# Part of the last block's first MLP layer moved between the units of a factorised interaction kernel, with another split of the pairs

**Trace summary.** The page is one execution under the profiler, slowest core; times in us unless marked ns, Lnnn a source line. Parts: engine busy times, 40 slices in busy tenths (PEclk is TensorE's granted clock), DMA queues, the critical chain, the costliest instruction groups (busy, mean ns, idle before and its releaser), DMA issues.

```text
span 1169.6 us, 24368 instructions
## 1 busy us (share of the span) xinstructions
PE 1152.0 (98%) x6020; PEld 448.4 (38%) x6020; DVE 1048.0 (90%) x952; ACT 1057.4 (90%) x8277; POOL 769.0 (66%) x1014
## 2 busy tenths in 40 slices
PE   7999999999999999999999999999999999999999
PEld 2433333433433344333444343433343434433333
DVE  7889999999879999999989899999997989989960
ACT  1299999999899999999989999999989999999971
POOL 8888885555555655688765555577775555557850
DMA  7142222222222224222222222222222222211100
GB/s 215 39 146 74 76 75 66 70 71 71 68 66 73 62 60 134 68 62 70 71 60 73 62 68 58 69 67 78 63 65 66 64 64 70 61 51 51 60 6 1
DMA packets 66470, 81.60 MB, mean 70 GB/s; under 512 B 15084, under 2 KB 41964, under 8 KB 66072
## 3 DMA queue, kind: packets, MB, share of 16 engines
q1 hardware_dynamic: 46736, 59.94, 16.9%
q0 software_dynamic: 19456, 19.96, 7.5%
q10 hardware_dynamic: 136, 0.14, 0.0%
HBM read 79.97 MB, written 0.01 MB: 68 GB/s over the span
## 4 chain that ended last, share of the span: by engine, by line
PE 89%; POOL 5%; DVE 3%; issue 2%; DMA 1%; ACT 0%; DVEq 0%; POOLq 0%
PE u_ps L1081 28%; PE u_ps L1085 28%; PE z_ps L1111 15%; PE turn_ps L1143 7%; POOL rows L977 3%; PE turn_ps L1043 3%; PE u_ps L1075 3%; PE turn_ps L1153 2%; PE u_ps L1143 2%; POOL zb L986 1%; DVE zb L1260 1%; DVE fprod L1252 1%; DVE rprod_V L1243 1%; PE turn_ps L1129 1%; DMA rows<-in_tbl,ids_all 1%
## 5 line engine op out<-in xcount | busy, mean ns | idle before, releaser
L1315 ACT ACTIVATE rprod_A<-rprod_A 128x64 f32<-128x64 f32 x4064 | 972.0, 243 | 21.3 <-DVE rprod_A L1238 12.5
L977 POOL DMA_INDIRECT rows<-in_tbl,ids_all x608 | 576.5, 948 | 314.4 <-PE u_ps L1081 107.7
L1315 ACT ACTIVATION_READ_ACCUMULATOR rprod_A<-rprod_A 128x1 f32 x4064 | 771.2, 190 | 0.0
L1252 DVE TENSOR_TENSOR fprod<-u_ps,x 128x1024 f32<-128x1024 f32 x380 | 456.5, 1215 | 25.2 <-PE u_ps L1085 24.6
L1085 PE MATMUL u_ps<-x,wf_ring 64*128 64x512 f32 x1520 | 396.7, 606 | 3.0 <-DVE rprod_V L1243 3.0
L1081 PE MATMUL u_ps<-wr_ring,x 64*128 64x512 f32 x1520 | 398.0, 609 | 1.1 <-DVE rprod_V L1243 1.0
L1243 DVE TENSOR_TENSOR rprod_A<-u_ps,rows 128x1024 f32<-128x1024 f32 x240 | 290.8, 1216 | 39.5 <-PE u_ps L1081 38.3
L1085 PEld LDWEIGHTS u_ps<-x,wf_ring 64*128 64x128 f32 x1520 | 135.9, 186 | 194.6 <-issue 152.7
L1081 PEld LDWEIGHTS u_ps<-wr_ring,x 64*128 64x128 f32 x1520 | 135.3, 186 | 191.7 <-issue 125.3
L1111 PE MATMUL z_ps<-fprod,ones 128*32 128x512 f32 x1520 | 193.2, 601 | 0.0
L997 POOL TENSOR_TENSOR rprod_P<-rprod_P 128x512 f32<-128x512 f32 (+4 forms) x225 | 136.6, 607 | 43.3 <-DVE rprod_P L1243 27.3
(11 more groups left out here) (45 smaller groups left out, 302.5 us busy)
## 6 DMA issues: line engine op xcount, KB each, us to landing
wf_ring<-in_w_standing SPq DMA_DIRECT2D x190, 128.0 KB
wr_ring<-in_w_moving SPq DMA_DIRECT2D x95, 256.0 KB
rows<-in_tbl,ids_all POOLq DMA_INDIRECT x608
mlp_sb<-in_mlp SPq DMA_DIRECT2D x1, 2308.0 KB, 9.0
mlp_sb<-in_mlp SPq DMA_DIRECT2D x1, 1792.0 KB, 7.7
mlp_sb<-in_tbl SPq DMA_DIRECT2D x6, 224.0 KB
wi_ring<-in_w_inner SPq DMA_DIRECT2D x20, 64.0 KB, 1.7
rows<-in_first_ids SPq DMA_DIRECT2D x4, 256.0 KB, 5.6
```

The costliest lines, as they stand in the source:

```text
L977: nc.gpsimd.indirect_dma_start(rows[:, v % ROW_SLOTS, s, par * DIM:(par + 1) * DIM], None, tables[f], bass.IndirectOffsetOnAxis(ap=ids_all ...
L1252: nc.vector.tensor_tensor(fprod[:, f % FPROD_SLOTS], u_ps[:, bank:bank + 2, :], other, ALU.mult).then_inc(prods_done, 1)
L1315: op = nc.scalar.activation(of[:, j, :], of[:, j, :], ACT.Copy, accum_out=sum_at(u, j))
```

**Starting point.**

| what | value |
|---|---|
| median of 3 runs | 1171.23 us (1170.93 to 1171.25) |
| the profiled execution: its own time | 1171.43 us |
| its span in the profile | 1169.6 us |
| TensorE matmul busy | 1152.0 us, 98% |
| VectorE busy | 1048.0 us, 90% |
| ScalarE busy | 1057.4 us, 90% |
| GpSimd busy | 769.0 us, 66% |
| granted TensorE clock | 1.00 throughout |
| standing and moving units: block 0, 1, 2, 3 | 122/73, 86/109, 86/109, 86/109 |
| stretch after the last unit | from about 1130.7 us to the end, 39 us |

**Reference program.**

```python
e = jnp.stack([tbl_0[ids[:, 0]], ..., tbl_39[ids[:, 39]]], axis=1)    # 2048 x 40 x 64
i_idx, j_idx = np.triu_indices(40, k=1)
viW = jnp.einsum('bpd,pde->bpe', e[:, i_idx, :], W)                    # W: 780 x 64 x 64
z = jnp.einsum('bpe,bpe->bp', viW, e[:, j_idx, :])                     # 2048 x 780
h = jnp.concatenate([z, dense_ctx], axis=1)                            # 2048 x 796
h = jnp.maximum(h @ W_top1 + b_top1, 0.0)                              # 796 x 512
h = jnp.maximum(h @ W_top2 + b_top2, 0.0)                              # 512 x 256
y = h @ W_top3                                                         # 256 x 1
```

**Change tried.**

`MOVED` changes in all blocks: block 0 has 126/69 units, blocks 1 and 2 have 90/105, and block 3 has 78/117. Three kinds of split mean that the layer-1 weights are laid out three times and loaded again before block 1 and before block 3 (before: only before block 1). In the last block a new step "p1" does layer 1 over four chunks (the first two of standing and the first two of moving units) once these are there; ScalarE copies the four partial results to `h1_sb`. The tail does layer 1 over the other three chunks; VectorE adds the partial result from `h1_sb` to the bank, and ScalarE then does the ReLU on SBUF. `Plan` gets other constants, a `flush` that does VectorE's waiting sums once a chunk of moving units is complete, and MLP steps of the last block every 10 units instead of 20. Duos no longer gate MLP steps once all are turned.

```diff
-MOVED = [(0, 4, 3, 4, 6), (0, 4, 5, 5, 12), (0, 4, 5, 5, 12), (0, 4, 5, 5, 12)]
+MOVED = [(0, 4, 2, 4, 6), (0, 3, 5, 5, 12), (0, 3, 5, 5, 12), (0, 4, 5, 7, 12)]
...
-STALL, GAP, SOON = 0.05, 0.2, 0.3
+STALL, GAP, SOON = 0.05, 0.2, 0.1
+FLUSH = 4
 MLP_GAP, MLP_PACE = 5, 20
-AHEAD, BEHIND = 2, 25
+AHEAD, BEHIND = 1, 15
+EARLY_F, EARLY_R = 2, 2
+MLP_LAST = 10
-A_MOST, P_MOST, V_MOST = 2, 2, 2
+A_MOST, P_MOST, V_MOST = 2, 2, 1
+def early_of(b):
+    return [("p1", b, m) for m in range(M1)] if b == NB - 1 else []
+def chunks_of(what, b):
+    shape = SHAPES[b]
+    early = [*range(EARLY_F), *range(shape.zf, shape.zf + EARLY_R)] if b == NB - 1 else []
+    return early if what == "p1" else [k for k in range(shape.zk) if k not in early]
...
+    def flush(self, b, n):
+        if len(self.r_units) >= R_FROM[b] + SHAPES[b].until[n] + FLUSH:
+            while self.queue["V"]:
+                c, kind, m, _ = self.units[self.queue["V"][0]]
+                if c != b or SHAPES[b].first_column(kind, m) >= P * (n + 1):
+                    return
+                self.vsum()
...
+        elif what == "p1":
+            at = max(at, self.z_at[Z_FROM[b] + EARLY_F - 1]) if len(self.z_at) >= Z_FROM[b] + EARLY_F else None
...
             steps += [("zr", b, c) for c in range(shape.zr)]
+            at = len(steps) - shape.zr + EARLY_R
+            steps[at:at] = early_of(b)
...
                 unit = self.choose(b, f, r)
+                if steps and steps[0][0] == "zr":
+                    self.flush(*steps[0][1:])
...
-                step_at = self.step_ready(steps[0]) if steps and turned > self.need + LEAST else None
+                step_at = self.step_ready(steps[0]) if steps and (turned > self.need + LEAST or turned == DUOS * NB) else None
...
-                elif step_at is not None and u - step_u >= MLP_PACE and step_at <= soon and (
+                elif step_at is not None and u - step_u >= (MLP_PACE if b < NB - 1 else MLP_LAST) and step_at <= soon and (
...
-                for k in range(shape.zk):
+                chunks = chunks_of(what, b)
+                for k in chunks:
                     n_rows = shape.z_rows(k)
                     op = pe.matmul(bank[:, :], w1_sb[0:n_rows, k, m * P:(m + 1) * P],
-                                   z_sb[0:n_rows, z_slot(b, k), :], start=(k == 0), stop=(k == shape.zk - 1))
+                                   z_sb[0:n_rows, z_slot(b, k), :], start=(k == chunks[0]), stop=(k == chunks[-1]))
...
+            def add(m):
+                use = TURN_AT["l1", NB - 1, m]
+                bank = turn_ps if use <= first_tail else u_ps[:, use - first_tail - 1, :]
+                dve.wait_ge(turned, use + 1)
+                dve.wait_ge(turn_read, TURN_AT["p1", NB - 1, m] + 1)
+                nc.vector.tensor_tensor(h1_sb[:, m, :], bank[:, :], h1_sb[:, m, :], ALU.add).then_inc(h1_added, 1)
...
+                if what == "p1":
+                    if m == 0:
+                        act.wait_ge(turned, TURN_AT["l2", b - 1, M2 - 1] + 1)
+                        act.wait_ge(y_out, 16 * b)
+                    nc.scalar.copy(h1_sb[:, m, :], bank[:, :]).then_inc(turn_read, 1)
+                elif what == "l1" and b == NB - 1:
+                    act.wait_ge(h1_added, m + 1)
+                    nc.scalar.activation(h1_sb[:, m, :], h1_sb[:, m, :], ACT.Relu,
+                                         bias=b1_sb[:, m:m + 1]).then_inc(turn_read, 1)
```

More of the change, by code:

```diff
@@ L601, in do_step @@
                     self.fold()
-        passes = {"zr": T_DUO / T_PASS, "l1": SHAPES[b].zk, "l2": M1, "l3": M2}[what]
+        passes = {"zr": T_DUO / T_PASS, "l2": M1, "l3": M2}.get(what) or len(chunks_of(what, b))
         ready = self.step_ready(ev)
@@ L606, in do_step @@
         self.done[ev] = self.pe_t + LAG_PE
-        self.bank_at = self.do_act(("copy", ev), self.done[ev], T_COPY if what in ("zr", "l3") else T_RELU)
+        ready = self.done[ev]
+        if what == "l1" and b == NB - 1:
+            while self.queue["V"]:
+                self.vsum()
+            self.dve.append(("add", n))
+            self.dve_t = max(self.dve_t, ready) + T_COPY
+            ready = self.dve_t + LAG_DVE
+        self.bank_at = self.do_act(("copy", ev), ready, T_COPY if what in ("zr", "p1", "l3") else T_RELU)
     def do_unit(self, unit):
@@ L685, in run @@
                     what = "duo"
-                elif stall > STALL and step_at is not None and step_at <= soon and u - step_u >= MLP_GAP:
+                elif stall > STALL and step_at is not None and step_at <= soon and u - step_u >= min(MLP_GAP, MLP_LAST if b == NB - 1 else MLP_GAP):
                     what = "step"
@@ L692, in run @@
                     if summed is not None:
-                        at = sum(ev[0] != "zr" or ev[1] <= summed for ev in steps)
+                        at = sum(ev[1] <= summed for ev in steps)
                         steps[at:at] = tail_of(summed)
@@ L839, in dlrm_tower @@
         sums_done = sem("sums_done")
+        h1_added = sem("h1_added")
         z_read = sem("z_read")
@@ L1130, in turn_z, with layer_1 @@
                 op.then_inc(turned, 1)
-            def layer_1(b, m):
-                ev = ("l1", b, m)
+            def layer_1(ev):
+                what, b, m = ev
                 bank = bank_for(ev, TURN_AT[ev])
                 shape = SHAPES[b]
-                if m == 0:
+                if m == 0 and what == "p1":
+                    pe.wait_ge(mlp_in, 16 * (1 + sum(KIND_OF[a] != KIND_OF[a + 1] for a in range(b))))
+                    pe.wait_ge(z_read, Z_FROM[b] + EARLY_F)
+                    pe.wait_ge(turn_read, TURN_AT["zr", b, EARLY_R - 1] + 1)
+                elif m == 0:
                     pe.wait_ge(mlp_in, 16 * (1 + sum(KIND_OF[a] != KIND_OF[a + 1] for a in range(b))))
@@ L1178, in _ @@
                     turn_z(b, n)
-                elif what == "l1":
-                    layer_1(b, n)
+                elif what in ("p1", "l1"):
+                    layer_1((what, b, n))
                 elif what == "l2":
@@ L1265, in _ @@
                     products(u)
+                elif what == "add":
+                    add(u)
                 elif what == "sum":
@@ L1335, in layer @@
                 bank = bank_of(ev)
-                if what == "l1":
+                if what == "p1":
[7 more added lines that the diff above has]
+                                         bias=b1_sb[:, m:m + 1]).then_inc(turn_read, 1)
+                elif what == "l1":
                     if m == 0 and b == 0:
```

**Forecast.** TensorE was taken as the bound. Minus 13.7, plus 13.7, plus 1.2, minus 3.4 and plus 5.2 made plus 3.0 us; with 5 to 6 given back, minus 2.5 was expected: 1168.7 us, range 1162.5 to 1173.5.

**Effect.**

| | before | changed |
|---|---|---|
| median | 1171.25 us (40 runs) | 1173.37 us (40 runs) |
| lowest to highest | 1170.56 to 1171.82 us | 1171.37 to 1174.75 us |
| span of the profiled execution | 1169.6 us | 1170.9 us |

What follows compares the result with a forecast made beforehand.

Steps and rivals of the forecast that it cites:

- After the last unit it is all TensorE, and the four chunks leave the end, minus 13.7 us: Tail: only TensorE work follows the last unit; moving four of layer 1's seven chunks out saves 13.7 us there.
- TensorE has no free time in the last block, so the steps cost there what they save: Last block, between units: TensorE is full, so the moved layer-1 matmuls add 13.7 us and by themselves save nothing.
- The steps and their turns: Last block: four layer-1 steps add 13.7 us of matmuls, and as excursions some 0.3 us each, plus 1.2.
- the 8 standing units fewer: Last block: the new split takes away 8 standing units, whose sums on TensorE cost 0.43 us each, minus 3.4 us.
- Plus 5.2 us of sums in the other blocks: Blocks 0 to 2: each gets 4 more standing units, whose sums on TensorE add 5.2 us.
- Fewer excursions give back 5 to 6 us: Order of units: 15 to 20 fewer excursions from the units, in 780 units, give back 5 to 6 us.
- the straight sum: Whole kernel: the terms added up before any gain from the order, plus 3.0 us.
- The additions on VectorE: Tail: VectorE's additions and the ReLU behind them hide beside layer 2's matmuls; no time was priced.
- the second reload of the weights: Layer-1 weights: in the slower case, their second reload holds up a weight load once; no separate size given.
- The way to the other side: Order gives back nothing, blocks 0 to 2 pay extra sums: 1174 us; slower by over 0.2% had chance 0.22.

**Why the prediction was wrong.**

**What was measured, and its cause.** The kernel became 2.1 us slower, 1173.37 us against 1171.25, because the sum over the last moving unit was given to ScalarE, which came to it late. Between the start of the last sums and layer 1 lay 6.18 us instead of 3.81, with TensorE idle for 2.3 us. Behind the pause its granted clock fell to its lower level for about 3.4 us, so that the first six of layer 1's records took 4.51 us instead of 2.8. With that one sum on GpSimd, as in the kernel before, the changed kernel took 1169.59 us where the kernel before took 1171.47; with three matmuls put into the pause it took 1171.92. Of the 4.0 us between slower by 2.1 and faster by 1.9, the pause is 2.2 to 2.4 us and the clock 1.7.

**"After the last unit it is all TensorE, and the four chunks leave the end, minus 13.7 us": the step that failed.** The matmuls did leave the end: layer 1 there would have fallen from 24.29 us to 10.6, and by the low clock took 12.25. But the stretch behind the last unit shrank by 9.7 us only, from 39.0 to 29.4. The forecast priced the tail by its matmuls and took the rest as it was before. Yet that rest is not all TensorE. In the kernel before, 1.4 us of the chain between the last sums and layer 1 are ScalarE's copies of the two last chunks:

```profile
1133.09 0.59 ACT acts L1326
1133.67 0.55 ACT acts L1331
```

The forecast did not ask who does the last moving sum in the new order, nor what a pause does to the clock. With the sum on GpSimd the stretch was 25.5 us, 13.6 less than before, so the term was right for a tail without the pause. ScalarE in the kernel before had the same effect: with that one owner changed it went from 1171.38 to 1178.94 us.

**"TensorE has no free time in the last block, so the steps cost there what they save": held in the sum, in part by luck.** The steps and their turns (plus 13.7 and 1.2) and the 8 standing units fewer (minus 3.4) come to plus 11.5 us in block 3, and 11.2 were measured. One term on each side was missing. Layer 1 over block 2, also done there, has 52 rows instead of 68 in its last chunk, and its four steps with the units behind them take some 2.5 us less; against that stand about 2 us lost in ways that were not taken apart. For the old split the rule itself held: with the early steps and the old split block 3 grew by 14.2 us, the tail shrank by 13.8, and the kernel took 1172.45 us. But the terms do not stand alone. With the new split, no steps and the old order block 3 took 0.4 us more than before, not 3.4 less. And with the steps taken out of the new order, TensorE was busy 5.84 of 10 us in a stretch where ScalarE was busy all 10, block 3 was shorter by 2.5 us only, and the kernel took 1180.49 us, 10.9 more. Eight more moving units leave TensorE room, and it is the steps that use it.

**"Plus 5.2 us of sums in the other blocks".** Blocks 0 to 2 together took 823.71 us, against 823.91. The twelve more standing units were paid back, in part by layer 1 over block 1: it takes 21.4 us in block 2's stretch instead of 24.8, as its last chunk too has 52 rows instead of 68 (half of it comes back in the units behind, 1.38 us instead of 0.96). Another part came by the order. The split alone, with the old order, took 1177.00 us, and its blocks 0 to 2 took 3.6 us longer than the changed kernel's; so the flush and the new constants are worth some 3.6 us there, together.

**"Fewer excursions give back 5 to 6 us".** Up to the last unit the straight sum was plus 13.7, 1.2 and 1.8 us, together 16.7; the traces show 11.0. So 5.7 us came back, the size that was forecast, but only in part by the means named and not in the block named. There are 235 returns from other work to a unit instead of 246, 11 fewer and not 15 to 20. All 11 are in blocks 0 to 2; the last block has 56 in both kernels, although the steps were to replace excursions there. The shorter last chunks of layer 1, in no term of the forecast, gave some 4 us.

**The additions on VectorE.** They hide, as forecast: layer 2 follows layer 1 without a pause, at 1160.03 us, and the second reload of the weights holds nothing up that shows in a block's length.

**The way to the other side.** It was named as "the order gives back nothing, 1174 us". The time was near that, 1173.37, for another reason; that is luck.

The Trainium skill, "TensorE: Matmul & The Clock Gate", section "What's actually happening", says that TensorE's clock comes through a gate that follows how busy the array has lately been, with two levels. The trace agrees in the tail: the record holds only 1.00 and 0.50, and the fall stands right behind the pause. No term above is taken from it.

**What to carry to other kernels.**

A tail that runs on one engine is only as short as its entry: before work is taken out of it, see who owns the last sum that it waits for, and give that to an engine that is done with it in time. Here a pause of 2.3 us on TensorE cost twice, by itself and by the clock behind it, another 1.7 us; so price both. Moving work out of the tail gains nothing where the same engine is full there; here it paid only together with a split that moved load from TensorE to the others, so such changes are to be measured together and with the last owner held fixed.

**What the runs showed of the hardware.**

**Pauses, and the clock behind them.** In the kernel before, the one pause in the tail, 0.9 us between the last turn and layer 1, leaves the clock at 1.00. In the changed kernel a wait of 2.3 us before the turn and one of 0.9 us behind it were followed by about 3.4 us at the lower level. In the kernel before with the last sum given to ScalarE it was a wait of 4.7 us, and nearly 7 us at the lower level. With the new split alone a wait of 1.25 us before the turn was followed by 3.4 us at the lower level in the profiled run; three of its five runs have a mean clock of 1.000.

In the profiled runs of two kernels (the changed one with three matmuls put into the pause, and the changed one with the last sum on GpSimd) the clock also fell at 586 us, with no long pause. TensorE had been busy 6.97 of the 8 us before, with turns of 128x128, four units and one wait of 0.9 us. The kernel with the last sum on GpSimd (us; busy us and instructions of TensorE's matmuls, its weight loads, VectorE, ScalarE and GpSimd; granted clock, DMA share, GB/s):

```profile
578.00:586.00 8.00, 6.97 (x58) 4.01 (x56) 7.69 (x7) 7.90 (x57) 6.75 (x11) 1.00 0.33 79
586.00:590.00 4.00, 4.00 (x16) 1.99 (x16) 3.85 (x4) 3.79 (x29) 2.89 (x6) 0.57 0.10 25
```

The changed kernel, with nearly the same 8 us before, kept its clock there in its profiled run:

```profile
578.00:586.00 8.00, 6.97 (x57) 4.05 (x56) 7.69 (x8) 7.90 (x56) 7.04 (x10) 1.00 0.23 74
586.00:590.00 4.00, 4.00 (x19) 1.50 (x19) 4.00 (x4) 3.86 (x31) 3.06 (x7) 1.00 0.17 50
```

So one and the same order may or may not lose clock at a spot. That goes with the spread of the runs of the kernel with the last sum on GpSimd, 1168.74 to 1170.64 us: the six with a mean clock of 1.000 took 1168.7 to 1169.6 us, the five with 0.999 took 1170.1 to 1170.6. A second fall of this kind, about 1 us by these two groups, would also explain the runs of the changed kernel with 0.996 or 0.997, whose median is 1.0 us above that of the runs with 0.999; this is not shown, as none of them was traced.

**A matmul of 36 or 52 rows runs beside the next unit's.** The last chunk of layer 1 over block 0 has 36 rows in the changed kernel, and its first record starts 0.01 us from the first of the next unit, which works on the other 64 rows (timeline: start, us, engine, line, operation):

```profile
327.59 0.69 PE L1189 MATMUL turn_ps<-acts,mlp_sb 36*128 36x512 f32 x1
327.60 0.69 PE L1122 MATMUL u_ps<-wr_ring,x 64*128 64x512 f32 x1
```

With 52 rows it is the same, 654.54 and 654.56 us in the changed kernel. With 68 rows, in the kernel before, the unit starts 0.52 us behind the last record of the chunk, at 612.91 against 612.39 us. So a layer-1 step over seven chunks followed by a unit takes 6.32 or 6.74 us with 52 rows in the last chunk, and 7.17 with 68. The Trainium skill, "TensorEngine Tiling (Array Packing)", section "Key Properties", says that tiles of the array work independently and may load weights and multiply at the same time; these two lines agree.
